# A graph network's layer 2: softmax per tile of 128 edges, sixteen tiles packed; layer 1's tables added by halves

## What was changed

The softmax of layer 2 becomes local to a tile of 128 edges. Scores go to eight rows a tile (`head` has 32 columns), and sixteen tiles share one 128 x 128 block of PSUM, four tiles to each of four column groups of TensorE. One scan forward and one backward over the block give each run's maximum within its tile. The values are made with edges on partitions, weighted, and summed over each run by a product with a one-hot of run ends (`end_col`, made in the set-up). The gathered rows are added to PSUM with `is_transpose=True`. A step of the loop now covers eight groups, and the order of stages on each engine is new. A stored row has 144 columns instead of 136, the last eight being the maxima. A new stage, `join_runs`, carries runs over tile borders: it loads the last row of each tile, scans over the tiles, and rewrites one row a tile. `update1`'s single reduction over eight tables becomes three additions.

```diff
 # set-up: ends of runs, restart masks by head, row numbers of run heads
+            dve.tensor_scalar(fresh_f[:], tiles(new)[:, :, 0], BIG, None, ALU.mult)
+            link(dve.tensor_scalar(tiles(goes)[:, :, 0:P - 1], tiles(new)[:, :, 1:P], -1.0, 1.0, ALU.mult, ALU.add))
+            link(dve.tensor_tensor(posend[:], pos[:], goes[:], ALU.mult))
+            link(dve.tensor_tensor(posend[:], pos[:], posend[:], ALU.subtract))
+            link(dve.tensor_tensor_scan(out=end[:, ::-1], data0=goes[:, ::-1], data1=posend[:, ::-1], initial=0.0, ...))
...
+            for t in range(16):
+                pe.wait_ge(s_cp, t + 15)
+                pe.transpose(p_tr[t % 2][:], end[:, t * P:(t + 1) * P], k.ident[0:Q, 0:Q]).then_inc(s_tr, 1)
...
+            for h in range(8):
+                sp.dma_start(k.NEWP.rearrange("(t h) e -> t h e", h=8)[:, h, :], k.NEW.rearrange("(t e) -> t e", e=P)
+                             ).then_inc(s_new, 16)
 # update1
-                dve.tensor_reduce(total[b][:]..., parts[b][:].rearrange("p t j d -> p (j d) t"), AX.X, ALU.add)
+                link(dve.tensor_tensor(parts[b][:, 0:4], parts[b][:, 0:4], parts[b][:, 4:8], ALU.add), i, b, 1)
+                link(dve.tensor_tensor(parts[b][:, 0:2], parts[b][:, 0:2], parts[b][:, 2:4], ALU.add), i, b, 2)
+                dve.tensor_tensor(total[b][:], parts[b][:, 0], parts[b][:, 1], ALU.add).then_inc(s_sum, 1)
 # layer2_edges, GpSimd: steps_back (two 128x512 operations) is gone, the gathers stay
-            pipelined4(pool, n, ((steps_back, 9), (gather, 3)), DEEPEST)
+            pipelined4(pool, n, ((gather, 3),), DEEPEST, width=WIDE)
 # layer2_edges, VectorE: maxima and sums (three scans) are gone
+            def running(i, b):     # once in four groups
+                dve.tensor_tensor_scan(out=top[q][:], data0=new[q][:, 0:P], data1=pS, op0=ALU.add, op1=ALU.max, initial=BIG)
+            def highest(i, b):     # once in four groups
+                dve.tensor_tensor_scan(out=high[q][:, ::-1], data0=new[q][:, P:0:-1], data1=top[q][:, ::-1], ...)
+            def shifted(i, b):     # once in four groups
+                dve.tensor_tensor(d[:], pS, high[b // 4][:], ALU.subtract).then_inc(s_d, 1)
+            def run_ends(i, b):
+                dve.tensor_tensor(ends[b % 2][:], place[:].unsqueeze(1).to_broadcast([P, TPG, P]),
+                                  k.end_col[:, ...].unsqueeze(2).to_broadcast([P, TPG, P]), ALU.is_equal)
+            def weighted(i, b):
+                dve.tensor_tensor(pvx[b % 2][:, :, 0:P]..., pV[:]..., pvx[b % 2][:, :, P:].unsqueeze(3).to_broadcast(...), ALU.mult)
-            pipelined4(dve, n, ((maxima, 9), (message, 6), (gated, 7), (onehot, 4), (sums, 9), (mlp_gated, 3, 1), (indices, 2)), DEEPEST)
+            pipelined4(dve, n, ((message, 6), (running, 9), (onehot, 4), (highest, 9), (run_ends, 12), (shifted, 9),
+                                (mlp_gated, 3, 1), (weighted, 13), (gated, 7), (indices, 2)), DEEPEST, width=WIDE)
 # layer2_edges, ScalarE: one exponent of 128x128 in four groups, pm copied once in four, weights and rows each group
-            pipelined4(act, n, ((attributes, 3), (alphas, 7), (rows, 10), (exponents, 9), (mlp_activated, 3, 1)), DEEPEST)
+            pipelined4(act, n, ((narrow, 10), (weights, 13), (rows, 14), (mlp_activated, 3, 1), (alphas, 7), (exponents, 9),
+                                (attributes, 2)), DEEPEST, width=WIDE)
 # layer2_edges, TensorE
-                    pe.matmul(pM[:, at], got[b][:, j, :], k.ident[:], start=False, stop=True)
+                    pe.matmul(pM[:, at], got[b % 4][:, j, :], k.ident[:], start=False, stop=True, is_transpose=True)
-                pe.matmul(pS[:], head[:], z[b % 2][:], start=True, stop=True).then_inc(s_S, 1)
+                for j in range(TPG):          # once in four groups
+                    for g in range(4):
+                        last = pe.matmul(pS[32 * g:32 * g + 32, :], head[:, j, :], z[b - 3 + g][:, j * P:(j + 1) * P],
+                                         start=(j == 0), stop=(j == TPG - 1), tile_position=(0, 32 * g))
+            def turned(i, b):                 # once in four groups
+                pe.transpose(pD[:, 0:P], p[q][:], k.ident[:])
+                pe.transpose(pD[:, P:2 * P], high[q][:], k.ident[:]).then_inc(s_T, 1)
-                pe.matmul(pV[:], wv[:], mT[b][:], start=True, stop=True).then_inc(s_V, 1)
+                for j in range(TPG):
+                    last = pe.matmul(pV[:, at], mT[b][:, at], wv[:], start=True, stop=True)
-                for j in range(TPG):
-                    pe.transpose(pT[:, j * P:(j + 1) * P], acc[b % 2][:, j * P:(j + 1) * P], k.ident[:])
-                    last = pe.matmul(D3[:, j, :], den[b % 2][:, j * P:(j + 1) * P], pick[:], start=True, stop=True)
+            def join(i, b):
+                for j in range(TPG):
+                    last = pe.matmul(joined[j // 2][:, j % 2, :], ends[b % 2][:, j, :], pvx[b % 2][:, j, :], start=True, stop=True)
-            pipelined4(pe, n, ((alpha, 7), (to_rows, 10), (mlp_linear, 3, 1), (score, 8), (summed, 5), (value, 8), (attributes, 2)), DEEPEST)
+            pipelined4(pe, n, ((turned, 10), (join, 14), (mlp_linear, 3, 1), (alpha, 7), (value, 13), (scores, 8), (summed, 5),
+                               (attributes, 2)), DEEPEST, width=WIDE)
 # between layer2_edges and update2 (J = 13 blocks of 128 tiles, L = 1664, four blocks to a PSUM bank)
+def join_runs(k, rows):
+            sp.dma_start(last_rows[:, 0:full, :], ends[0:full * P].rearrange("(j p) d -> p j d", p=P))
...
+            for j in range(J):
+                pool.indirect_dma_start(out=head_rows[0:width(j), j, :], out_offset=None, in_=rows, in_offset=...)
+            pool.wait_ge(s_new, 1)
+            for j in range(J):
+                pool.indirect_dma_start(out=rows, out_offset=..., in_=head_rows[0:width(j), j, :], in_offset=None)
...
+                    last = pe.transpose(banks[x][:, j * P:(j + 1) * P], last_rows[:, j0 + j, 0:P], k.ident[:])
...
+            link(dve.tensor_tensor_scan(out=top[:, 1:], data0=chain_m[:], data1=mf[:], op0=ALU.add, op1=ALU.max, initial=BIG))
...
+            dve.tensor_tensor_scan(out=Ds[:, 1:], data0=r[:], data1=Df[:], op0=ALU.mult, op1=ALU.add, initial=0.0)
+            dve.tensor_tensor_scan(out=Ns[:, 1:], data0=r[:], data1=Nf[:], op0=ALU.mult, op1=ALU.add, initial=0.0)
...
```

More of the change, by code:

```diff
@@ L35 @@
 W1COLS = P + 2
-W2COLS = P + 8
+W2COLS = P + 16
+WIDE = 8
 BIG = -1.0e30
@@ L70, in uses, with nth8, after8, quad @@
     return (b - d) % SLOTS, i if steps == 0 else i + steps
-def stages(i, n, lags):
-    for b in range(SLOTS):
+def nth8(i, b, less=0):
+    return i * WIDE + (b + 1 - less)
+def after8(i, b, d):
+    return not isinstance(i, int) or i * WIDE + b >= d
+def quad(i, b, less=0):
+    return i * (WIDE // 4) + (b // 4 + 1 - less)
+def before8(i, b, d):
+    return (i, b - d) if b >= d else (i - 1, b - d + WIDE)
+def stages(i, n, lags, width=SLOTS):
+    for b in range(width):
         for stage, lag, *past in lags:
-            at, slot = i - (lag - b + SLOTS - 1) // SLOTS, (b - lag) % SLOTS
-            if not isinstance(at, int) or (at >= 0 and at * SLOTS + slot < n * SLOTS + sum(past)):
+            at, slot = i - (lag - b + width - 1) // width, (b - lag) % width
+            if not isinstance(at, int) or (at >= 0 and at * width + slot < n * width + sum(past)):
                 stage(at, slot)
-def pipelined4(eng, n, lags, deepest, peel_last=False):
-    extra = (deepest + SLOTS - 1) // SLOTS
+def pipelined4(eng, n, lags, deepest, peel_last=False, width=SLOTS):
+    extra = (deepest + width - 1) // width
     end = n - 1 if peel_last else n
     for i in range(min(end, extra + 1)):
-        stages(i, n, lags)
+        stages(i, n, lags, width)
     if end > extra + 1:
         with eng.Fori(extra + 1, end) as i:
-            stages(i, n, lags)
+            stages(i, n, lags, width)
     for i in range(end, n + extra):
-        stages(i, n, lags)
+        stages(i, n, lags, width)
 def pipelined(eng, n, body, deepest=2):
@@ L187, in setup_edges @@
     k.TB0, k.TB1, k.TB2 = (k.dram(f"by_rank_{n}", (k.NP + P, w)) for n, w in enumerate((P, W1COLS, P)))
-    s_fill, s_edge, s_in, s_f, s_dve, s_off, s_mask, s_out, s_tr, s_cp, s_head, s_ident = (
-        k.sem("se_" + x) for x in "fill edge in float dve off mask out tr cp head ident".split())
+    s_fill, s_edge, s_in, s_f, s_dve, s_off, s_mask, s_out, s_tr, s_cp, s_head, s_ident, s_place, s_end = (
+        k.sem("se_" + x) for x in "fill edge in float dve off mask out tr cp head ident place ends".split())
     with ExitStack() as c, nc.Block() as block:
@@ L198, in setup_edges @@
         off = k.sb(c, "off", [Q, 1])
+        goes, pos, posend, end = (k.sb(c, f"q_e{n}", [Q, 2048]) for n in range(4))
+        chain_f, fresh_f, row_f, tile_row = (k.sb(c, f"q_t{n}", [Q, 16]) for n in range(4))
+        row_i = k.sb(c, "q_head_row", [Q, 16], I32)
```

(196 more changed lines are left out.)

397 lines of the change are left out of this document (270 added, 127 removed).

## The computation

```python
# layer 1, last steps: per source node, a weighted sum over its edges
denom = segment_sum(ee, src)
out = segment_sum(attn[:, None] * mapped[dst], src)          # then relu, added to x

# layer 2
message = (node @ w_src + b_src)[src] + (node @ w_dst)[dst]  # 128 wide, one row an edge
rad_w = silu(silu(attr @ fc_w1 + b1) @ fc_w2 + b2) @ fc_w3 + b3
message = (message * edge_attr * rad_w) @ w_sep + b_sep
msg_h = message.reshape(n_edges, 8, 32)                      # 8 heads, 16 alphas and 16 values
score = einsum('ehk,ahk->eh', smooth_leaky_relu(msg_h[:, :, :16]), alpha_dot)
att = segment_softmax(score, edge_dst)                       # over the edges of one dst
out = segment_sum(msg_h[:, :, 16:] * att[..., None], edge_dst)
x = x + out.reshape(n_nodes, 128) @ w_proj + b_proj
```

## Baseline

| what | value |
|---|---|
| median of three runs | 12,334.9 us |
| profiled execution, its own time | 12,333.07 us |
| its span in the profile | 12,331.0 us |
| TensorE busy over the span | 8,248.3 us (67%) |
| VectorE busy over the span | 7,383.2 us (60%) |
| ScalarE busy over the span | 3,809.5 us (31%) |
| GpSimd busy over the span | 8,930.0 us (72%) |
| mean granted clock of TensorE | 0.792 |

### One profiled run, no edit

One profiled execution on the slowest core, in us unless ns is written; L12 is line 12 of the kernel. 1 busy time (PEld: TensorE's weight loads), 2 busy tenths in 40 slices (PEclk: granted clock), 3 DMA queues, 4 the chain that ended last, 5 costly groups with the idle time before them and its releaser, 6 DMA issues. The chain is left out here.

```text
span 12331.0 us, 231520 instructions
## 1 busy us (share of the span) xinstructions
PE 8248.3 (67%) x43525; PEld 6063.7 (49%) x43525; DVE 7383.2 (60%) x19758; ACT 3809.5 (31%) x8650; POOL 8930.0 (72%) x7813
## 2 busy tenths in 40 slices
PE   0499999978555555555318999999999933333334
PEld 0366666646555555555215666666666523333333
DVE  5333333353555555555677999999999972222223
ACT  3122222221333333333104555555555401111111
POOL 3377777753788888888517888888888737777776
PEclk9999999985777777777658999999999955555555
DMA  6277777730777777787745666666666515555554
GB/s 235 75 206 210 208 210 209 209 102 22 145 139 142 139 142 142 139 143 140 149 131 144 167 167 167 167 167 167 168 166 167 144 48 127 130 130 130 130 128 124
DMA packets 2399711, 1842.18 MB, mean 149 GB/s; under 512 B 458290, under 2 KB 2102507, under 8 KB 2399068
## 3 DMA queue, kind: packets, MB, share of 16 engines
q1 hardware_dynamic: 1830246, 1302.32, 37.8%
q0 software_dynamic: 399616, 461.34, 20.8%
q10 hardware_dynamic: 169776, 77.74, 2.6%
HBM read 1314.36 MB, written 529.39 MB: 150 GB/s over the span
## 5 line engine op out<-in xcount | busy, mean ns | idle before, releaser
L1196 POOL DMA_INDIRECT added<-e_py,e_to x1568 | 2455.9, 1566 | 496.9 <-issue 391.8
L1506 POOL DMA_INDIRECT e_got<-by_node,e_idx x1568 | 1926.8, 1229 | 446.8 <-issue 390.2
L1817 POOL DMA_INDIRECT e_got<-by_node,e_idx x1568 | 1479.4, 944 | 631.9 <-issue 425.6
L712 POOL DMA_INDIRECT e_got<-by_node,e_idx x1568 | 1490.9, 951 | 489.2 <-issue 429.0
L1336 PE MATMUL e_pY<-e_mx,e_eq 128*128 128x130 f32 x3136 | 651.7, 371 | 1325.7 <-DVE e_mx L1273 1325.2
L1869 PE MATMUL e_pC<-ident,e_got 128*128 128x128 f32 x1568 | 436.0, 434 | 1334.9 <-DMA e_got<-by_node,e_idx 1333.5
L1336 PEld LDWEIGHTS e_pY<-e_mx,e_eq 128*128 128x128 f32 x3136 | 564.8, 269 | 1379.0 <-issue 720.7
L1869 PEld LDWEIGHTS e_pC<-ident,e_got 128*128 128x128 f32 x1568 | 280.9, 217 | 1490.0 <-issue 1225.5
L1837 DVE TENSOR_TENSOR_SCAN e_scan<-e_keep,e_scan,e_pC 128x512 f32<-128x512 bf16 x391 | 500.5, 1280 | 745.1 <-PE e_pT L1877 744.2
L1326 PE MATMUL e_pX<-e_win,e_oh 128*128 128x130 f32 x3136 | 818.3, 352 | 20.9 <-DMA e_win<-by_rank 20.9
L1854 ACT COPY e_row<-e_pT 128x512 f32<-128x512 f32 x392 | 229.7, 586 | 1821.7 <-PE e_pT L1877 1820.0
(11 more groups left out here) (266 smaller groups left out, 23846.2 us busy)
## 6 DMA issues: line engine op xcount, KB each, us to landing
edge_rows<-e_row SPq DMA_DIRECT2D x784, 256.0 KB, 2.6
e_rel<-rank_in_window SPq DMA_DIRECT2D x588, 256.0 KB
e_win<-by_rank SPq DMA_DIRECT2D x2352, 64.0 KB
edge_rows<-e_row SPq DMA_DIRECT2D x392, 272.0 KB
e_new<-new_run SPq DMA_DIRECT2D x392, 256.0 KB, 3.5
e_srow<-src_float SPq DMA_DIRECT2D x196, 512.0 KB
e_ea<-w_padded SPq DMA_DIRECT2D x196, 512.0 KB, 4.4
e_win<-by_rank SPq DMA_DIRECT2D x1176, 65.0 KB
```

What stands on the lines that cost most here:

```text
L712: pool.indirect_dma_start(out=got[b][:, j, :], out_offset=None, in_=plain, in_offset=bass.IndirectOffsetOnAxis(ap=idx[b][:, j:j + 1], axis ...
L1196: pool.indirect_dma_start(out=k.ADD[b % SETS * TPG + j], out_offset=bass.IndirectOffsetOnAxis(ap=to[b][:, j:j + 1], axis=0), in_=py[b][:, ...
L1506: pool.indirect_dma_start(out=got[b][:, j, :], out_offset=None, in_=plain, in_offset=bass.IndirectOffsetOnAxis(ap=idx[b][:, j:j + 1], axis ...
L1817: pool.indirect_dma_start(out=got[b][:, j, :], out_offset=None, in_=plain, in_offset=bass.IndirectOffsetOnAxis(ap=idx[b][:, j:j + 1], axis ...
```

## Forecast, written ahead of the run

Layer 2's edge loop was taken as full on TensorE and VectorE, then bound by TensorE alone. Savings of 460 us there and 50 in layer 1's update, less 125 for joining and set-up, gave 11,950 us, range 11,780 to 12,130.

## Timing with the edit

Run time went down by 2.6%.

The changed kernel takes 12,007.62 us (median of four runs, 12,006.43 to 12,009.61) against 12,335.09 us: the ratio is 0.9735, interval 0.9718 to 0.9752, or 327 us less. The prediction said 11,950 us, 11,780 to 12,130.

A forecast was written before the change was run, and what follows sets the result against it.

The forecast's parts named there:

- Both engines full in the old loop: Layer 2's edge loop before the change: TensorE busy 990 and VectorE 987 us of 1000, about 8.28 us a group.
- TensorE alone binds the new loop: Layer 2's changed loop: VectorE falls to about 5 us a group, so only TensorE sets the pace.
- The terms of TensorE's sum: Layer 2's loop, per group: 2.29 us of dropped stages and cheaper row adding, against joining products, packed score and packed transposes.
- the saving by the transposes: Layer 2's summing stage: gathered rows added by transposes instead of products, 0.49 us less a group for four tiles.
- the joining products: Layer 2's loop on TensorE: four added products, an estimated 1.04 us a group.
- the packed score: Layer 2's loop on TensorE: 0.25 us a group if its four column groups overlap, 0.9 if in series.
- 6.85 to 7.5: Forecast us a group for TensorE in layer 2's changed loop, from the sum of its terms.
- likeliest 7.1: Layer 2's changed loop: 7.1 us a group, 1.2 us less for each of 392 groups, saving about 460 us.
- Layer 1's update: 52 reductions of 3.76 us become three additions of about 2.3 us together; 50 us of 75 counted, as transfers partly bind.
- The joining stage: New stage after layer 2's loop: a serial chain over 13 blocks of tiles, costing about 100 us.
- Set-up: Longer set-up in the changed kernel, costing about 25 us.
- The rival: Layer 2: late score chain stalls TensorE each step, group stays 8.3 us, about 12,430 us in all; slower given 0.05.

## Review

### Why the prediction was right, and where it was off

The main cause: layer 2's loop before was full on VectorE (987 us of 1,000) and TensorE (990) at once, and the change cut both. TensorE's list set the new pace: a group took 8.33 us before (288 in 2,400 us) and 7.46 after, and the loop, first gather to last store, fell from 3,301 to 2,947 us. With these 354 us, 48 from layer 1's update, 70 lost to the joining stage and some 6 lost ahead of layer 1's update, the whole is 327 us faster (ratio 0.9735).

- **Both engines full in the old loop: right in the main.** With the gathered rows' transposes alone put into the kernel before, TensorE's busy time fell from 990 to 942 us of 1,000 and the time did not move (ratio 1.0): VectorE held the pace, and relieving TensorE alone was worth nothing. With one of VectorE's three scans replaced by a copy the time fell by only 110 us, and TensorE rose to 998 of 1,000. VectorE stayed full there too (986), because one of its products took 0.58 us longer beside a GpSimd operation. So it is not shown how much VectorE's relief alone could have earned: no run takes away all three scans, and none takes away only GpSimd's two operations, which the change drops too. This product took 948 ns before and 681 after; over 392 groups that is about 105 us, an estimate of GpSimd's part.
- **TensorE alone binds the new loop: right.** VectorE is busy 632 us of 1,000, 4.72 us a group where about 5 was forecast, and with products put back for the transposes the changed kernel took 188 us more, 0.48 us for each of 392 groups (0.46 by the ratios).
- **The terms of TensorE's sum: right.** Forecast and measured, in us a group: the saving by the transposes 0.49 and 0.43; the joining products 1.04 and 1.12; the packed score 0.25 if its four column groups overlap, and about 0.26 measured (32 records of 128 columns in 1.02 us for four groups). The 0.9 for column groups in series would be 0.98 by the spacing of the rows (0.245 us for two records of 128 columns); they overlapped. With the two waits below removed a group takes 6.92 us, the mean of two steps of 6.59, one of 6.76 with the packed transposes and one of 7.74 with the scores: the low end of the forecast 6.85 to 7.5.
- **The step that failed: "likeliest 7.1" us a group, 460 us saved.** It added TensorE's stages as if they followed each other without a wait, and the changed kernel took 7.46 us. The new order puts the join (the products with the one-hot of run ends) directly behind the attributes' transpose, and both use one bank of PSUM, so the join waits until ScalarE has copied the transpose out: 0.69 us where 0.11 is work. Before, a 512-wide product ran between the two. With the transpose moved ahead of the summing products, and the stores issued by ScalarE instead of SyncE, the kernel took 11,794.6 us, 213 us less; with the stores moved alone it took 12,007.5, no change. With the transpose moved alone it gained only 74 us, since SyncE's issues, 14.5 us for two groups without a wait, then made the stores late. The old group, too, was taken as 8.28 us and is 8.33 on average.
- **Luck.** That 7.46 us still lies within 6.85 to 7.5 is luck: the upper bound stood for column groups in series, and what used up the range was a wait that the sum did not have. The loop fell 106 us short of its 460.
- **The smaller terms.** Layer 1's update saved 48 us (50 forecast): its additions take 2.37 us where the reduction took 3.75, and while the update runs the DMA share rises from 0.78 to 0.94, which suggests that transfers take part of the rest. The joining stage cost 70 us (100 forecast). Set-up cost about 5 (25 forecast; layer 0's gathers began at 609.1 us instead of 604.6), and why so little was not traced. These two costs, set too high, gave back 50 of the 106 us by chance, and the forecast time was 58 us too low.
- **The rival** that packed scores arrive late and stall each step did not come: TensorE's packed transposes waited for the exponents about 1 us in all between 6,700 and 9,500 us. (Its 12,430 us is about 12,420 by the prediction's own terms.) The order of stages did cost time, but through a shared bank.

### What to carry to other kernels

Where two engines are both full, count a change by the one that stays fuller, and expect little from relieving one alone: here nothing on TensorE, 110 us for one scan on VectorE. When stages are reordered, list for each neighbouring pair which bank or buffer they share: a sum of stage lengths misses a wait that only the order makes. After a wait is taken away, look at the queue that issues the transfers before promising the gain, for here SyncE's list (7.2 us a group) stood 0.2 us behind it.

### What the runs showed of the hardware

- A product of VectorE that reads two tiles in SBUF took 0.68 us where GpSimd only issued gathers, 0.95 us when a GpSimd operation overlapped its start, and 1.53 us (mean) when it began just behind the start of one; in one such step GpSimd's operation ended at 8,500.84 us and the product at 8,501.38, 0.54 us later. The Trainium skill, "SBUF — State Buffer", section "Who interferes with whom", says that an instruction of VectorE with two inputs in SBUF contends with a GpSimd instruction that reads SBUF, and its summary that the second one to issue blocks until the first has ended. The trace agrees: 0.54 of the product's 0.68 us were left after GpSimd's end.
- Four column groups of fp32 products overlapped: 32 records of 128 columns in 1.02 us, where in the summing stage of the kernel before 16 records of 128 columns held 1.96 us, so 3.8 times the rate. The Trainium skill, "TensorE: Matmul & The Clock Gate", section "Measured speedup vs the span model", gives 2.38 times for three column tiles; no run here has three.
- The time to issue can pace a loop: with the attributes' transpose moved, SyncE needed 7.2 us a group while the transfers kept the DMA engines 65% busy, and moving one store a group from its list to ScalarE was worth 139 us. The Trainium skill, "DMA: Bandwidth & Descriptors", section "Issuing engines are not separate DMA queues", calls the time saved by spreading issues "usually small relative to the DMA itself"; here it was not small.
